# A recurrence with its 1024 steps written out, and constant matmuls in TensorE's waits

**Trace summary.** The page is one execution under the profiler, slowest core; times in us unless marked ns, Lnnn a source line. Parts: engine busy times, 40 slices in busy tenths (PEclk is TensorE's granted clock), DMA queues, the critical chain, the costliest instruction groups (busy, mean ns, idle before and its releaser), DMA issues. The chain is left out here.

```text
span 7891.5 us, 226744 instructions
## 1 busy us (share of the span) xinstructions
PE 6495.6 (82%) x89716; PEld 4712.3 (60%) x89716; DVE 5667.9 (72%) x26551; ACT 2809.4 (36%) x7326; POOL 2006.1 (25%) x2075
## 2 busy tenths in 40 slices
PE   8999999999976666666666666679999999999887
PEld 5656656565656565655656565656565665656544
DVE  6676767676767777777777777777767676767566
ACT  4444444444432222222222222234444444444311
POOL 4443535353510000000000000034444353535200
PEclk9999999999975555555555555579999999999988
DMA  0000000000000000000000000000000000000000
GB/s 29 13 5 15 2 15 2 15 2 15 2 15 2 2 2 2 2 2 2 2 2 2 2 2 2 2 4 2 15 13 5 13 5 15 2 15 2 19 2 13
DMA packets 31109, 55.67 MB, mean 7 GB/s; under 512 B 2031, under 2 KB 25290, under 8 KB 28234
## 3 DMA queue, kind: packets, MB, share of 16 engines
q1 hardware_dynamic: 29614, 40.54, 1.6%
q10 hardware_dynamic: 412, 0.42, 0.0%
HBM read 39.91 MB, written 1.05 MB: 5 GB/s over the span
## 5 line engine op out<-in xcount | busy, mean ns | idle before, releaser
L1048 PE MATMUL g_bank<-hbuf,Wgates 128*128 128x2 f32 x2048 | 601.4, 363 | 1022.4 <-DVE hbuf L1136 968.4
L1048 PEld LDWEIGHTS g_bank<-hbuf,Wgates 128*128 128x128 f32 x2048 | 513.5, 312 | 1138.2 <-DVE hbuf L1136 1083.4
L1090 ACT ACTIVATE tg<-g_bank 128x2 f32<-128x2 f32 x1024 | 176.1, 172 | 1689.5 <-PE g_bank L1048 1689.5
L1156 POOL TENSOR_TENSOR xB<-hbuf,xA 128x32 f32 x64 | 16.4, 256 | 2851.5 <-DVE hbuf L1136 2851.5
L371 POOL TENSOR_TENSOR t1a<-t1a,t2a 128x1024 f32<-128x1024 f32 x192 | 451.6, 2354 | 712.7 <-DVE t2a L523 712.7
L371 POOL TENSOR_TENSOR t1b<-t1b,t2b 128x1024 f32<-128x1024 f32 x192 | 451.6, 2353 | 710.4 <-DVE t2b L523 710.4
L1060 PE MATMUL e_bank<-tg,Weg 128*128 128x2 f32 x2048 | 579.3, 352 | 0.0
L1110 DVE TENSOR_SCALAR sg<-es 128x4 f32<-128x4 f32 x1024 | 174.1, 170 | 554.9 <-ACT es L1092 554.9
L1032 PEld LDWEIGHTS s_bank<-hparts,Wparts 128*128 128x128 bf16 x12288 | 571.1, 117 | 0.0
L1060 PEld LDWEIGHTS e_bank<-tg,Weg 128*128 128x128 f32 x2048 | 515.1, 312 | 0.0
L1032 PE MATMUL s_bank<-hparts,Wparts 128*128 128x2 bf16 x12288 | 469.4, 165 | 0.0
(11 more groups left out here) (435 smaller groups left out, 16398.1 us busy)
## 6 DMA issues: line engine op xcount, KB each, us to landing
Wqkv<-in_L_ffn_Wqkv SPq DMA_DIRECT2D x13, 1536.0 KB, 6.6
Wo<-in_L_ffn_Wo SPq DMA_DIRECT2D x13, 512.0 KB, 7.8
W<-in_L_ffn_W SPq DMA_DIRECT2D x12, 341.0 KB
W<-in_L_ffn_W SPq DMA_DIRECT2D x12, 128.0 KB
xt<-in_L_attn_x SPq DMA_DIRECT2D x2, 512.0 KB
rope<-in_rope SPq DMA_DIRECT2D x1, 1024.0 KB, 7.1
out<-ot SPq DMA_DIRECT2D x4, 256.0 KB
W<-in_L_ffn_W SPq DMA_DIRECT2D x12, 42.5 KB
```

The lines of the kernel that those rows point to most:

```text
L1048: pe.matmul(g_bank[j][:, s * B:(s + 1) * B], Wg[:, 3, 1, :], h, start=False, stop=True, skip_group_check=True).then_inc(g_done, 1)
L1090: act.activation(tg[:, :], g_bank[j][:, s * B:(s + 1) * B], ACT.Tanh).then_inc(tg_ready, 1)
```

**Starting point.**

| what | value |
|---|---|
| median of 3 runs | 7890.5 us |
| profiled execution, its time | 7893.26 us |
| profiled execution, its span | 7891.5 us |
| PE busy, share of the span | 6495.6 us, 82% |
| DVE busy | 5667.9 us, 72% |
| mean granted TensorE clock | 0.797 |
| granted clock from 2100 to 2200 us (transformer) | 1.00 |
| granted clock from 2250 to 2304 us (norm, ahead of the recurrence) | 0.76 |
| granted clock from 3500 to 4500 us (recurrence) | 0.50 |
| PE / DVE / ACT busy from 3500 to 4500 us | 640.17 / 765.29 / 241.51 us |

**Computes.**

```python
def step(carry, inp):
    h, c, n = carry
    xi_t, xf_t, xg_t, xo_t = inp          # projections of x, for all steps
    i_t = sigmoid(xi_t + h @ Wih)
    f_t = sigmoid(xf_t + h @ Wfh)
    g_t = tanh(xg_t + h @ Wgh)
    o_t = sigmoid(xo_t + h @ Woh)
    c_t = f_t * c + i_t * g_t
    n_t = f_t * n + i_t * exp(g_t @ Weg + beg)
    h_t = o_t * (c_t / n_t)
    return ((h_t, c_t, n_t), h_t)
```

**Modification.** The loop over rounds goes: all 1024 steps are written out, with no barrier and no clearing of semaphores between them. Ahead of the first step TensorE does 33 bf16 matmuls of constants (an identity as the stationary operand, the attention mask as the moving one; the first of 512 columns, the others of 448) into the bank of g that the next chunk will start anew. In each step, behind the product with Weg and the projections, it does 3 of them (2 in every second step), into the columns 64 to 511 of g's bank, which nobody reads. The work of the other engines in a step is the same as before.

```diff
-ROUND = 8 * CH
...
+            def keep_busy(j):
+                pe.matmul(g_bank[j][:, 64:512], c.identb[:, :], c.mask[:, 0:NT - 1, :].rearrange("p t j -> p (t j)"),
+                          start=False, stop=True, skip_group_check=True)
+
             if first_round:
                 for which in range(9):
                     project(0, PAD, which)
+                pe.matmul(g_bank[1][:, 0:512], c.identb[:, :], c.mask[:, :, :].rearrange("p t j -> p (t j)"),
+                          start=True, stop=True, skip_group_check=True)
+                for _ in range(32):
+                    keep_busy(1)
                 return
-            for n in range(ROUND):
+            for n in range(T):
...
                 if s % 2 == 1:
-                    project(1 - j, it * ROUND + (PAD + (k + 1) * CH), s // 2)
+                    project(1 - j, PAD + (k + 1) * CH, s // 2)
                 if s == 0:
                     project(1 - j, 0, 8)
+                for _ in range(2 if s % 2 else 3):
+                    keep_busy(j)
...
-        with nc.Fori(0, T // ROUND) as it:
-            with nc.Block() as block:
...
-                    for n in range(ROUND):
...
-            for semaphore in counted:
-                nc.gpsimd.sem_clear(semaphore)
-            nc.all_engine_barrier()
+        with nc.Block() as block:
...
+                for n in range(T):
```

More of the change, by code:

```diff
@@ L1010, in _, with tensor_steps @@
                 dve.tensor_tensor(Wparts[:, :, 2, :], wrest[:, :, :], Wparts[:, :, 1, :], ALU.subtract).then_inc(w_split, 1)
-        def tensor_steps(pe, it, first_round):
+        def tensor_steps(pe, first_round):
             def project(j, at, which):
@@ L1026, in project @@
                 else:
-                    lhsT, rhs = Wg[:, gate, 0, :], c.xA[:, :, bass.ds(at, CH)]
+                    lhsT, rhs = Wg[:, gate, 0, :], c.xA[:, :, at:at + CH]
                 return pe.matmul(out, lhsT, rhs, start=first, stop=False, skip_group_check=True)
@@ L1071, in _ @@
             def _(pe):
-                tensor_steps(pe, 0, True)
+                tensor_steps(pe, True)
             @block.scalar
@@ new lines, in recurrence_phase, with _ @@
+        with nc.Block() as block:
+            @block.tensor
+            def _(pe):
+                tensor_steps(pe, False)
+            @block.scalar
+            def _(act):
+                for n in range(T):
+                    k, s = divmod(n, CH)
+                    j = k % 2
+                    act.wait_ge(g_done, n + 1)
+                    act.activation(tg[:, :], g_bank[j][:, s * B:(s + 1) * B], ACT.Tanh).then_inc(tg_ready, 1)
+                    act.wait_ge(s_done, n + 1)
+                    act.activation(es[:, :, :].rearrange("p g b -> p (g b)"), s_bank[j][:, s * 2 * B:(s + 1) * 2 * B],
+                                   ACT.Exp, scale=-1.0).then_inc(es_ready, 1)
+                    act.wait_ge(o_done, n + 1)
+                    act.activation(eo[:, :], o_bank[j][:, s * B:(s + 1) * B], ACT.Exp, scale=-1.0).then_inc(eo_ready, 1)
+                    if n:
+                        act.wait_ge(n_done, n)
+                    act.wait_ge(e_done, n + 1)
+                    act.activation(ex[:, :], e_bank[j][:, s * B:(s + 1) * B], ACT.Exp).then_inc(ex_ready, 1)
+            @block.vector
+            def _(dve):
+                for n in range(T):
+                    k, s = divmod(n, CH)
+                    j = k % 2
+                    if s == 0 and k >= 2:
+                        dve.wait_ge(y_done, k - 1)
+                    dve.wait_ge(es_ready, n + 1)
+                    dve.tensor_scalar(sg[:, :, :], es[:, :, :], 1.0, None, ALU.add).then_inc(sg_done, 1)
+                    dve.wait_ge(eo_ready, n + 1)
+                    dve.tensor_scalar(so[:, :], eo[:, :], MOST, 1.0, ALU.min, ALU.add).then_inc(so_done, 1)
+                    dve.wait_ge(sg_done, 2 * n + 1)
+                    dve.reciprocal(sg[:, :, :], sg[:, :, :]).then_inc(sg_done, 1)
+                    dve.wait_ge(so_done, n + 1)
+                    dve.tensor_tensor(nso[:, :], cn[:, 1, :], so[:, :], ALU.mult).then_inc(nso_done, 1)
+                    dve.wait_ge(sg_done, 2 * n + 2)
+                    dve.tensor_tensor(iso[:, :], sg[:, 0, :], so[:, :], ALU.mult)
+                    dve.wait_ge(nso_done, n + 1)
+                    dve.tensor_tensor(fno[:, :], nso[:, :], sg[:, 1, :], ALU.mult).then_inc(fno_done, 1)
+                    dve.tensor_tensor(fcn[:, :, :], cn[:, :, :], sg[:, 1:2, :].to_broadcast([P, 2, B]), ALU.mult)
+                    dve.tensor_tensor(ig[:, :], sg[:, 0, :], tg[:, :], ALU.mult).then_inc(ig_done, 1)
+                    dve.wait_ge(fno_done, n + 1)
+                    dve.wait_ge(ex_ready, n + 1)
+                    for b in range(B):
+                        last = dve.scalar_tensor_tensor(out=no[:, b:b + 1], in0=ex[:, b:b + 1], scalar=iso[:, b:b + 1],
+                                                        in1=fno[:, b:b + 1], op0=ALU.mult, op1=ALU.add)
+                    last.then_inc(no_done, 1)
+                    dve.wait_ge(ig_done, n + 1)
+                    dve.tensor_tensor(cn[:, 0, :], ig[:, :], fcn[:, 0, :], ALU.add)
+                    dve.wait_ge(no_done, n + 1)
+                    dve.reciprocal(rn[:, :], no[:, :]).then_inc(rn_done, 1)
+                    dve.wait_ge(rn_done, n + 1)
+                    h = hbuf[j][:, :, s]
+                    dve.tensor_tensor(h, cn[:, 0, :], rn[:, :], ALU.mult).then_inc(h_ready, 1)
+                    dve.tensor_tensor(hparts[:, 0, :], cn[:, 0, :], rn[:, :], ALU.mult).then_inc(h_first, 1)
+                    dve.wait_ge(h_first, n + 1)
+                    dve.tensor_tensor(hparts[:, 1, :], h, hparts[:, 0, :], ALU.subtract).then_inc(h_split, 1)
+                    dve.tensor_tensor(hrest[:, :], h, hparts[:, 0, :], ALU.subtract).then_inc(rest_done, 1)
+                    dve.wait_ge(rest_done, n + 1)
+                    dve.tensor_tensor(hparts[:, 2, :], hrest[:, :], hparts[:, 1, :], ALU.subtract).then_inc(h_split, 1)
+                    for b in range(B):
+                        last = dve.scalar_tensor_tensor(out=cn[:, 1, b:b + 1], in0=ex[:, b:b + 1], scalar=sg[:, 0, b:b + 1],
+                                                        in1=fcn[:, 1, b:b + 1], op0=ALU.mult, op1=ALU.add)
+                    last.then_inc(n_done, 1)
+                    dve.wait_ge(n_done, n + 1)
+            @block.gpsimd
+            def _(pool):
+                for k in range(T // CH):
+                    pool.wait_ge(h_ready, (k + 1) * CH)
+                    at = PAD + k * CH
+                    pool.tensor_tensor(c.xB[:, :, at:at + CH], hbuf[k % 2][:, :, :], c.xA[:, :, at:at + CH],
+                                       ALU.add).then_inc(y_done, 1)
```

**Effect.** Run time stayed within half a per cent, down by 0.41%.

The changed kernel took 7865.85 us (median of 5 runs, 7857.77 to 7866.91) against 7893.7 us of the kernel before on the same chips: a ratio of 0.9959, 95% interval 0.9946 to 0.9972. By the medians it is faster by 28 us, by the ratio by 32 us: about 0.4%, small but clear of the noise, where 7575 us had been predicted.

The account below looks back on a forecast made before the run. The recurrence was taken as bound by its chain of dependent steps (TensorE, ScalarE, VectorE), 2.72 us each. 7890.5 - 69 (boundaries) - 256 (clock) + 8 (opening) = 7574 us; predicted 7575, range 7520 to 7770.

Parts of the forecast that it names:

- the clock: TensorE in the recurrence: 33 matmuls raise its clock from 0.50 to 1.00, 2 or 3 per step hold it; 256 us over 1024 steps.
- the densely fed transformer: Another kernel, taken as the model for holding TensorE's clock; its 128x128 fp32 weight load took 141 ns against 310 ns in g.
- The gain of a full clock: TensorE's part of each step, start of g to start of es, falls from 0.95 to 0.7 us: 0.25 us less per step.
- The boundaries: Seven boundaries between rounds of the recurrence, put at 69 us together beyond 1023 steps of 2.72 us, go when written out.
- The constants: Constant matmuls in each step's TensorE idle time, 1.23 or 0.76 us; at most 336 ns each at full clock, ending before next h.
- The opening: The constant matmuls ahead of the first step, put at about 8 us of cost, partly under the block's start.
- a clock that stays at 0.50, with constants that overlap: Rival for the recurrence: constants overlap well at the low clock, only the boundaries are won, near 7820 us; no separate chance given.
- The way to slower: Clock stays 0.50, unoverlapped constants cost up to twice 336 ns each, steps grow 0.79 and 0.58 us, about 8520 us; slower 0.08.

**Why the prediction was wrong.**

**The main cause: the clock was not held.** The prediction said that 33 matmuls would raise TensorE's clock to 1.00 and that 2 or 3 in each step would hold it, worth 256 us. The first half came true, the second did not: the clock stood at 1.00 from 2310 to 2316 us, for two steps of 1024, and at 0.50 from there to the end of the recurrence. What is left of the change is the written-out loop, less what the constants cost. With the steps written out and no constants at all the kernel took 7838.02 us, 50 us below the kernel before on the same chip; by the traces 45 of them are the seven boundaries between rounds, and 5 the end of the last round. The changed kernel is only 28 us below the kernel before by the medians, 32 by the ratio. So the constants, which were to bring 256 us, cost 18 us by the ratios; the traces show 17 of it, 9 us in the steps and 7 us by the later start of the first.

**That it was the dose was shown, not only argued.** The dose is the number of constants in a step, 2 or 3 in the changed kernel. With the opening kept and nothing else changed, the clock of the recurrence was 0.50 with 3 or 4, 0.50 with 5 or 6, 0.83 on average with 6 or 7, where it rose and fell, and 1.00 with 20. The times were 7905.45, 8616.23, 8009.14 and 9944.35 us. None of these is below the 7838.02 us without constants. A dose between 7 and 20 was not tried. By the estimate from the rows of the run with 6 or 7, one of 7 or 8 that held the clock would make a step some 2.68 us long, against 2.74 without constants, so a small gain isn't ruled out.

**The reason was taken from the wrong comparison.** The clock was expected to hold "as the densely fed transformer did". The transformer streams operands of 64 to 512 columns back to back; a step of the recurrence is mostly matmuls of 2 columns. The profile before had the warning: TensorE was busy for 640 of 1000 us of the recurrence at a clock of 0.50, so being busy for that much had not raised it. With 5 or 6 constants it was busy for 3486.00 of 3486.00 us by its records, and the clock was still 0.50. What the throttle counts in place of busy time, no run shows. The Trainium skill, "TensorE: Matmul & The Clock Gate", section "HAM oscillation — how this bites in real kernels", puts a fall of the clock down to idle gaps between groups of matmuls. The run with 5 or 6 constants differs, and the measurement decides: its clock fell from 1.00 to 0.50 between 2313 and 2320 us, with TensorE busy for 6.95 of these 7.00 us. The same page of the Trainium skill, section "What's actually happening", has the low clock as the default that activity lifts; the opening matmuls of this case, at which it went from 0.50 to 1.00, agree.

**The gain of a full clock was over-sized.** The prediction put it at 0.25 us per step. The steps that ran at 1.00 took 2.57 us in the changed kernel and 2.55 us with 6 or 7 constants, against 2.72 us: 0.15 to 0.17 us. TensorE's part of the chain runs from the start of g, the first matmul of a step, to the start of es, the exponential of the sums of i and f. It fell from 0.95 to 0.78 us, not to the 0.7 estimated. The last two matmuls of i and f follow the third part of h, which VectorE ends 0.48 us behind the start of g at either clock; what comes behind that fell from 0.47 to 0.30 us, where the estimate needs 0.22. Held throughout, the full clock would have been worth about 1023 x 0.17 = 174 us, not 256.

**The boundaries were over-sized.** They were put at 69 us, all that the stage takes beyond 1023 steps of 2.72 us. By the time from one step's tanh to the next they cost 48 us, and written out without constants the stage was 45 us shorter. The rest, 21 us, was never theirs: the plain step takes 2.726 us and not 2.72, which makes 6 us, and 64 steps of 2.8 to 3.1 us, spread over the stage, make 15. Writing out the steps leaves both: without constants the stage takes 2806.7 us, 24 us above 1023 x 2.72. What holds up the 64 steps stays open.

**The constants were not free even where they fit.** The prediction had them end before the next h; at the half clock three of them take 1.28 us, and in the first step of a chunk, behind a matmul of the next chunk's biases, they end late: those steps take 2.92 us against 2.75 us without constants. These 64 steps account for the 9 us by which the stage is longer (2816.0 against 2806.7). The opening moves its start by 7 us (2310.5 against 2303.2), close to the 8 us of the prediction.

**The rivals were named, but priced too low.** For a clock that stays at 0.50, with constants that overlap, the prediction said that only the boundaries are won and the time ends near 7820 us. That is what happened, and the 46 us to the measured time are mostly the boundaries, over-sized by some 20 us, and the constants, priced there at nothing; yet the stated range ended at 7770 us. The way to slower, constants that don't overlap at the low clock and 8520 us, did not come, because they do overlap: three at the half clock took 1.28 us together, not 3 x 0.67 us.

**What to carry to other kernels.**

A full TensorE queue is no proof of a full clock: read the granted clock by stretch, and when work is added to hold it, expect that the dose must be found on the chip; every dose below the one that held it was pure cost here. Work out first what the clock is worth on the chain itself; here half of TensorE's part can't end before VectorE has made the third part of h, and 0.17 us per step was all there was. When two edits come together, price each by itself: the plain one, fewer barriers, made the whole gain. And price it by its own rows: what a stage takes beyond its plain steps isn't all due to the barriers.

**What the runs showed of the hardware.**

TensorE's clock can stay at 0.50 while its records show no idle time for 3486 us. With the same narrow matmuls in each step, only the number of wide ones (448 columns) beside them decided: with 5 or 6 in a step and fewer the clock was 0.50, with 6 or 7 it was 0.83 on average, and with 20 it was 1.00. With 6 or 7 in a step the clock moved between its two levels, 1.2 and 2.4 GHz, through the stage, and full-clock steps of 2.55 us stood beside half-clock steps of up to 4.1 us.

A step with a barrier of all engines, cleared semaphores and the loop's turn in it took 9.38 to 9.96 us where a plain one takes 2.72: about 6.9 us more for each boundary.
